# Normalized rows made on ScalarE as x * rstd + shift instead of on VectorE

### What does this kernel compute?

```python
def _layernorm(x, axis=-1, eps=1e-05):
    m = jnp.mean(x, axis=axis, keepdims=True)
    v = jnp.var(x, axis=axis, keepdims=True)
    return (x - m) / jnp.sqrt(v + eps)

x = x + 0.5 * ffn(_layernorm(x))     # 64 routed experts of width 32, top 8, and 2 shared ones of width 256
x = x + mixer(_layernorm(x))         # gated state-space mixer, 4 heads of 64, state 128
x = x + 0.5 * ffn(_layernorm(x))
```

### Which lines change?

The normalized rows leave VectorE's program and enter ScalarE's, in the same slots of the tables. ScalarE computes `Identity(x * rstd + shift)` with one scale and one bias for each row. GpSimd makes `shift = -mean * rstd` with two more small instructions beside the two that make rstd, and ScalarE waits for it. Both routers (16) and mixers (8) are changed.

```diff
@@ scalar_program
+    def normalized(o, b, rstd, shift, sem):
+        for t in range(TPB):
+            last = nc.scalar.activation(o[:, t, :], m.x[:, b, t * D:(t + 1) * D], ACT.Identity,
+                                        bias=shift[:, t:t + 1], scale=rstd[:, t:t + 1])
+        last.then_inc(sem, 1)
+
     def router(r, rel):
+        if rel == STEPS[r]["xn"]:
+            act.wait_ge(*done(s["r_shift"], r))
+            normalized(m.r_xn[:, r % 2, :, :], RUNS[r][1], m.r_rstd[:, r % 2, :], m.r_shift[:, r % 2, :], s["r_xn"])
...
     def mixer(b, rel):
+        if rel == MT["xn"]:
+            act.wait_ge(*done(s["shift"], b))
+            normalized(m.xn, b, m.rstd, m.shift, s["xn"])
@@ vector_program
-        if rel == STEPS[r]["xn"]:
-            dve.wait_ge(*done(s["r_rstd"], r))
-            for t in range(TPB):
-                last = nc.vector.tensor_scalar(m.r_xn[:, p, t, :], x_of(b, t), m.r_moments[:, p, t, 0:1],
-                                               m.r_rstd[:, p, t:t + 1], ALU.subtract, ALU.mult)
-            last.then_inc(s["r_xn"], 1)
...
-        if rel == MT["xn"]:
-            dve.wait_ge(*done(s["rstd"], b))
-            for t in range(TPB):
-                last = nc.vector.tensor_scalar(m.xn[:, t, :], x_of(b, t), m.moments[:, t, 0:1],
-                                               m.rstd[:, t:t + 1], ALU.subtract, ALU.mult)
-            last.then_inc(s["xn"], 1)
@@ pool_program
-    def root(var, moments, out, moments_done, var_done, out_done, n):
-        pool.wait_ge(*done(moments_done, n))
-        nc.gpsimd.tensor_scalar(var, moments, 1.0, EPS, ALU.mult, ALU.add).then_inc(var_done, 1)
-        pool.wait_ge(*done(var_done, n))
-        nc.gpsimd.tensor_tensor(out, var, m.minus_half[:, 0:TPB], ALU.pow).then_inc(out_done, 1)
+    def scale_and_shift(p, moments, n, side):
+
+        var, neg_mean, rstd, shift = p
+        pool.wait_ge(*done(s[side + "moments"], n))
+        nc.gpsimd.tensor_scalar(var, moments[:, :, 1], 1.0, EPS, ALU.mult, ALU.add
+                                ).then_inc(s["r_var" if side else "var_eps"], 1)
+        nc.gpsimd.tensor_scalar(neg_mean, moments[:, :, 0], -1.0, None, ALU.mult).then_inc(s[side + "neg_mean"], 1)
+        pool.wait_ge(*done(s["r_var" if side else "var_eps"], n))
+        nc.gpsimd.tensor_tensor(rstd, var, m.minus_half[:, 0:TPB], ALU.pow).then_inc(s[side + "rstd"], 1)
+        pool.wait_ge(*done(s[side + "neg_mean"], n))
+        pool.wait_ge(*done(s[side + "rstd"], n))
+        nc.gpsimd.tensor_tensor(shift, neg_mean, rstd, ALU.mult).then_inc(s[side + "shift"], 1)
```

More of the change, by code:

```diff
@@ L247, in tensors @@
     m.r_var, m.r_rstd = sb("r_var", [P, 2, TPB]), sb("r_rstd", [P, 2, TPB])
+    m.r_neg_mean, m.r_shift = sb("r_neg_mean", [P, 2, TPB]), sb("r_shift", [P, 2, TPB])
     m.r_xn = sb("r_xn", [P, 2, TPB, D])
@@ L257, in tensors @@
     m.var_eps, m.rstd = sb("var_eps", [P, TPB]), sb("rstd", [P, TPB])
+    m.neg_mean, m.shift = sb("neg_mean", [P, TPB]), sb("shift", [P, TPB])
     m.xn = sb("xn", [P, TPB, D])
@@ L294 @@
     *[f"{bank}_{end}" for bank in "abcd" for end in ("ready", "read")],
-    "r_stats", "r_moments", "r_var", "r_rstd", "r_xn", "r_xT", "xn_hi", "xn_lo", "weights",
+    "r_stats", "r_moments", "r_var", "r_neg_mean", "r_rstd", "r_shift", "r_xn", "r_xT", "xn_hi", "xn_lo", "weights",
     "logits", "peak", "shifted", "probs", "top", "rest", "top_sum", "top_inv", "top_probs", "cwq",
-    "stats", "moments", "var_eps", "rstd", "xn", "xT_hi", "tap0", "tap", "chan",
+    "stats", "moments", "var_eps", "neg_mean", "rstd", "shift", "xn", "xT_hi", "tap0", "tap", "chan",
     "neg_abs", "exp_na", "ln_u", "u", "u_inv", "u_fix", "ln1p", "dt", "dA", "dt_after",
@@ L920, in router @@
         if rel == STEPS[r]["rstd"]:
-            root(m.r_var[:, p, :], m.r_moments[:, p, :, 1], m.r_rstd[:, p, :], s["r_moments"], s["r_var"],
-                 s["r_rstd"], r)
+            scale_and_shift((m.r_var[:, p, :], m.r_neg_mean[:, p, :], m.r_rstd[:, p, :], m.r_shift[:, p, :]),
+                            m.r_moments[:, p, :, :], r, "r_")
         if rel == STEPS[r]["xn_hi"]:
@@ L946, in mixer @@
         if rel == MT["rstd"]:
-            root(m.var_eps[:, :], m.moments[:, :, 1], m.rstd[:, :], s["moments"], s["var_eps"], s["rstd"], b)
+            scale_and_shift((m.var_eps[:, :], m.neg_mean[:, :], m.rstd[:, :], m.shift[:, :]), m.moments, b, "")
         for t in range(TPB):
```

### Where does the old version spend its time?

The page is one execution under the profiler, slowest core; times in us unless marked ns, Lnnn a source line. Parts: engine busy times, 40 slices in busy tenths (PEclk is TensorE's granted clock), DMA queues, the critical chain, the costliest instruction groups (busy, mean ns, idle before and its releaser), DMA issues.

```text
span 760.3 us, 10643 instructions
## 1 busy us (share of the span) xinstructions
PE 721.2 (95%) x3024; PEld 485.7 (64%) x3024; DVE 497.2 (65%) x1273; ACT 422.6 (56%) x737; POOL 257.4 (34%) x412
## 2 busy tenths in 40 slices
PE   6899989998999899989998998999999989999997
PEld 5546656765676567666765775667567756676653
DVE  4256586679486786766766867578768685674432
ACT  4445666566656655754575546645754567444542
POOL 4112053426342353343431534344415252431100
PEclk9999999999999999989999999899999998999999
DMA  7344433232343333332422333434223323344443
GB/s 284 98 137 123 123 87 115 81 97 73 91 108 81 83 84 100 102 90 74 127 65 77 90 103 93 104 71 104 69 77 89 106 86 102 88 109 112 128 138 107
DMA packets 53706, 77.46 MB, mean 102 GB/s; under 512 B 17808, under 2 KB 17936, under 8 KB 53264
## 3 DMA queue, kind: packets, MB, share of 16 engines
q1 hardware_dynamic: 53360, 76.49, 36.6%
q10 hardware_dynamic: 288, 0.29, 0.1%
HBM read 72.51 MB, written 4.19 MB: 101 GB/s over the span
## 4 chain that ended last, share of the span: by engine, by line
PE 76%; ACT 8%; DVE 7%; SPq 3%; DMA 3%; issue 2%; POOL 0%; DVEq 0%; ACTq 0%; POOLq 0%
PE acc_ps L388 29%; PE up_ps L375 8%; PE up_ps L374 8%; PE up_ps L376 8%; PE d_ps L510 4%; DVE r_xn L715 4%; PE b_ps L356 3%; SPq L316 3%; PE acc_ps L392 2%; PE b_ps L407 2%; DMA gates<-gate_rows 2%; DVE hidden L691 2%; PE a_ps L492 1%; PE c_ps L476 1%; PE d_ps L506 1%
## 5 line engine op out<-in xcount | busy, mean ns | idle before, releaser
L388 PE MATMUL acc_ps<-hidden,w 128*128 128x512 f32 x640 | 329.8, 601 | 1.6 <-DVE hidden L691 1.6
L542 ACT ACTIVATE up_ps<-up_ps,small 128x512 f32<-128x512 f32 x256 | 168.1, 662 | 223.3 <-PE up_ps L376 223.0
L691 DVE TENSOR_TENSOR hidden<-up_ps,gates 128x512 f32<-128x512 f32 x256 | 174.0, 686 | 162.4 <-ACT up_ps L542 123.9
L374 PE MATMUL up_ps<-xn_hi,w_hi 128*128 128x512 f32 x320 | 247.1, 772 | 5.2 <-DVE hidden L691 3.3
L375 PE MATMUL up_ps<-xn_lo,w_hi 128*128 128x512 f32 x320 | 128.4, 401 | 0.0
L376 PE MATMUL up_ps<-xn_hi,w_lo 128*128 128x512 f32 x320 | 128.1, 400 | 0.0
L388 PEld LDWEIGHTS acc_ps<-hidden,w 128*128 128x128 f32 x640 | 111.5, 193 | 25.8 <-issue 6.9
L374 PEld LDWEIGHTS up_ps<-xn_hi,w_hi 128*128 128x128 f32 x320 | 61.5, 192 | 85.7 <-issue 61.8
L375 PEld LDWEIGHTS up_ps<-xn_lo,w_hi 128*128 128x128 f32 x320 | 61.7, 193 | 70.9 <-issue 69.7
L376 PEld LDWEIGHTS up_ps<-xn_hi,w_lo 128*128 128x128 f32 x320 | 61.2, 191 | 14.7
L542 ACT ACTIVATE hidden<-up_ps,small 128x512 f32<-128x512 f32 x64 | 43.1, 687 | 26.7 <-PE up_ps L376 25.9
(11 more groups left out here) (180 smaller groups left out, 1105.8 us busy)
## 6 DMA issues: line engine op xcount, KB each, us to landing
gates<-gate_rows SPq DMA_DIRECT2D x1024, 64.0 KB, 2.1
gate_rows<-weights SPq DMA_DIRECT2D x64, 32.0 KB, 1.7
out_x<-x_res SPq DMA_DIRECT2D x8, 256.0 KB, 2.2
x_res<-in_x SPq DMA_DIRECT2D x1, 1536.0 KB, 14.2
w<-in_w SPq DMA_DIRECT2D x1, 1280.0 KB, 10.5
gate_chan<-in_w SPq DMA_DIRECT2D x1, 1024.0 KB, 7.9
x_res<-in_x SPq DMA_DIRECT2D x2, 256.0 KB, 7.2
seg<-in_win SPq DMA_DIRECT2D x1, 386.0 KB, 11.0
```

Source lines behind the costliest of these rows:

```text
L374: nc.tensor.matmul(o, wh, m.xn_hi[:, r % 2, :], start=True, stop=False)
L388: nc.tensor.matmul(m.acc_ps[:, :], m.w2[:, k * P:(k + 1) * P], m.hidden[:, n % RING, :], start=k == 0, stop=k == BLOCKS - 1).then_inc(s["d ...
L542: nc.scalar.activation(o if is_routed(n) else m.hidden[:, n % RING, :], o, ACT.Silu, bias=m.small[:, C_B1 + block_of(n):C_B1 + block_of(n) ...
L691: nc.vector.tensor_tensor(m.hidden[:, n % RING, :], m.up_ps[n % UP_BANKS][:, :], m.gates[:, g % GATE_RING, :], ALU.mult).then_inc(s["gated ...
```

### How long did it take before?

| | before |
|---|---|
| time, median of 3 runs | 762.88 us (758.94 to 764.84) |
| profiled execution, its own time | 762.33 us |
| its span | 760.3 us |
| TensorE matmuls busy | 721.2 us, 95% |
| VectorE busy | 497.2 us, 65% |
| ScalarE busy | 422.6 us, 56% |
| GpSimd busy | 257.4 us, 34% |
| chain that ended last | PE 76%, ACT 8%, DVE 7% |
| share of `r_xn` (L715) in that chain | 4% |

### Faster or slower?

Run time went down by 2.5%.

| | before | after |
|---|---|---|
| time, median | 760.91 us (758.18 to 764.84, 4 runs) | 742.59 us (742.23 to 743.73, 4 runs) |
| profiled execution, its span | 760.3 us | 740.9 us |
| TensorE busy | 721.2 us | 713.8 us |
| TensorE idle (span less busy) | 39.1 us | 27.1 us |

The ratio of the changed kernel's time to that of the kernel before is 0.9747 (95% interval 0.9708 to 0.9786), and the medians of the table lie 18.3 us apart. Between the two profiled executions 12.0 us of TensorE's idle time are gone, and its matmuls, the same 3024 of them, take 7.4 us less.

A forecast was written before the change was run, and what follows sets the result against it. TensorE was taken to bound the kernel, busy 690.21 of the 720 us between 40 and 760 us. 762.9 less 18 of waits and 10 of lost clock gave about 735 us, range 722 to 752.

The forecast's parts named there:

- the 3.48 us of four pieces: At the router in the timeline, VectorE begins the four pieces at 321.80 us and needs 3.48 us for them.
- TensorE's largest wait is the one before the transposes of the routers' rows: TensorE's largest wait by far: nine times before the transposes of a router's normalized rows, 24.1 us in all.
- Shift (`-mean * rstd`, made by GpSimd) is there 0.5 us after rstd: Two added small GpSimd instructions, priced by one of 0.19 us, put shift some 0.5 us after rstd, near 321.0.
- four ScalarE pieces take 1.3 us: ScalarE's scale-and-bias over 512 columns takes 0.79 us; four of 128 columns were estimated at 1.3 us.
- TensorE has only just arrived: At the router's transposes, rows ready near 322.5 us instead of 325.3, when TensorE has only just arrived.
- The late start of VectorE's pieces behind other work: VectorE has rstd at 320.5 us but begins the four pieces only at 321.80, behind other work of the slot.
- ScalarE's later silus are absorbed by the three `up_ps` banks: ScalarE's later silus start up to 3 us late, which the three banks should absorb.
- VectorE is freed at the same time: VectorE is freed while ScalarE's later silus start up to 3 us late; no size of its own given.
- Of 24.1 us of waits before the transposes about 18 go: TensorE's waits before the routers' transposes: about 18 of 24.1 us go, subtracted from the time in full.
- About 10 us of lost clock come back: TensorE's lower granted clock, mostly behind these waits by estimate: about 10 of some 14 us lost come back.
- ScalarE's waits for shift could stall TensorE and turn the sign: ScalarE waits in 24 places, stalling TensorE 1.5 us where moments come late; near 772 us; slower by over 1%: 0.04.

### Why was the prediction right in direction and too large in size?

The forecast was 735 us, in a range from 722 to 752 us; the changed kernel took 742.59 us, where the kernel before took 760.91.

**Main cause.** VectorE made the normalized rows in four instructions, and at eight of the 16 routers (those of runs 3, 5, 6, 8, 9, 11, 12 and 14) these ran beside GpSimd's products of 128x512. There each piece was held until the GpSimd instruction beside it ended: four took 3.4 to 3.5 us instead of 1.1 to 1.5. TensorE stood 2.3 to 3.2 us for the rows, VectorE's next gate product (hidden values times gates) came late, and behind five of the eight waits the granted clock fell (0.66 or 0.83 over ten microseconds, 1.00 behind the other three). ScalarE, beside the same products, makes the rows in 1.65 us. With the products left out for all batches but the first, the kernel before took 739.04 us with the rows still on VectorE, and the changed kernel 740.65: the collision is the cost that the change avoids. The forecast took the 3.48 us of four pieces as it stood in the trace and did not ask what made them so long; it was right about the wait without its cause.

The Trainium skill, "SBUF — State Buffer", section "Who interferes with whom", says that a VectorE instruction in a two-port mode, which `tensor_scalar` can take, and a GpSimd instruction exclude each other for their whole length, while ScalarE waits for neither. The trace agrees for VectorE and ScalarE: a VectorE piece takes 336 ns at the shortest and up to 1078 ns beside GpSimd products of 1.04 us, and ScalarE's piece stays between 478 and 497 ns everywhere.

Point by point:

- *TensorE's largest wait is the one before the transposes of the routers' rows, 24.1 us in nine places.* Right for the eight later places: with the rows of these eight routers alone moved to ScalarE, the kernel took 739.99 us (ratio 0.9720), all of the gain. The ninth, at the start of the kernel, became longer.
- *Shift (`-mean * rstd`, made by GpSimd) is there 0.5 us after rstd, four ScalarE pieces take 1.3 us, and TensorE has only just arrived.* Shift held: the negated mean lets rstd begin 0.19 us later (0.46 instead of 0.27 us behind the start of the variance step), and shift ends 0.35 us after rstd, 0.54 in sum. But the pieces take 1.65 us: an instruction of 128 columns is 482 ns, more than a quarter of one of 512 columns (0.79 us). TensorE still waits about 0.5 to 0.6 us at each of the eight. The late start of VectorE's pieces behind other work, which the forecast also named, was worth little: with the products left out TensorE stood 1.16 us at four routers, and the move to ScalarE then won nothing. The Trainium skill, "ScalarE: Activation LUTs", section "What ACT_TABLE_LOAD costs", prices an ACTIVATE with two per-partition operands at 186 + 2 x 93 + 0.833 x 128 ns, which as an estimate is 479 ns; the trace agrees with its 482 ns.
- *ScalarE's later silus are absorbed by the three `up_ps` banks, and VectorE is freed at the same time.* Right, and by one run the freed VectorE is the larger part of the gain. With the whole change in place but VectorE still making the same rows for nobody, the kernel took 755.02 us (ratio 0.9901): TensorE then waited 8.5 us for gate products, where it waits 2.5 in the changed kernel.
- *Of 24.1 us of waits before the transposes about 18 go.* This is the step that failed: it took the waits that vanish as time won. At the eight routers 17.5 of 22.0 us went, but the first wait of the kernel, where VectorE's four pieces had taken 1.11 us and ScalarE's take 1.65, grew from 2.06 to 3.92 us, so the waits named fell by 15.6 us, to 8.5, and TensorE's idle time by only 12.0. At four routers TensorE now runs up to the next thing that is late, `cwq`, a router's last step on GpSimd, at the end of the queue of products: 4.1 us in five places instead of 0.7 in one. Waits on the convolution taps and on `dx_after`, steps of the mixers on VectorE and GpSimd, took 3.1 us more. With the products left out of the changed kernel the wait for `cwq` fell to 0.7 us.
- *About 10 us of lost clock come back.* TensorE's matmuls became 7.4 us shorter, and that this comes near is partly luck, for two errors offset each other. From 40 to 740 us the granted clock rose from 0.98 to 1.00: all of the loss there came back, where the forecast had 10 of 14 us. But in the first 40 us it fell from 0.96 to 0.87, which is 0.09 x 40 = 3.6 us of full speed lost. Why it fell there is not shown. The longer first wait may be the reason; but in the kernel before without the products of the later batches, whose first 40 us are the same program, it was 0.83, with a first wait of 2.4 us.
- *ScalarE's waits for shift could stall TensorE and turn the sign.* The waits for shift came, 30.1 us in 18 places, but TensorE's only listed wait on a silu was one of 1.6 us (0.7 in the kernel before).

So both terms were of the right kind and too large: 18 was 12.0 and 10 was 7.4, together 19.4 us between the profiled executions and 18.3 between the medians, where 28 was forecast.

### What carries over to other kernels?

When one VectorE instruction has a short and a long duration for the same shape, look at what GpSimd does at that moment before blaming VectorE's load: here the engine was busy 65% of the time, and eight collisions made the difference. Moving the few instructions that collide where TensorE waits for them was enough; the other sixteen places could have stayed, even the mixers' rows, whose pieces are held as well (median 649 ns) but which nobody waits for. Count a removed wait only down to the next thing that is late behind it, and count what the held engine owes to others.

### What did the hardware show beyond that?

The same wait did not always cost clock. In the kernel before, TensorE stood 3.16 us for a router's rows near 179 us and 3.17 us near 325 us, and the matmuls right behind the first ran at full speed:

```profile
179.52 1.02 PE L388 MATMUL acc_ps<-hidden,w 128*128 128x512 f32 x2
...
326.31 1.92 PE L388 MATMUL acc_ps<-hidden,w 128*128 128x512 f32 x2
```

The granted clock of the ten microseconds from 170 us is 1.00, and still 1.00 from 179 to 189 us; that of the ten from 322 us is 0.66, a mix of the levels 2.4 and 1.2 GHz. Of the four waits of 2.3 us, two were followed by a lower clock (0.83 in the ten microseconds from 399 and from 549 us) and two were not. After the change the granted clock is 1.00 from 40 to 740 us, and runs agree within 1.5 us, where the kernel before spread over 6.7 us in its 4 runs. Over 13 further runs of the kernel before, the time is longer where the granted clock of the whole execution is lower: 758.25 us at 0.985, 766.8 us at 0.970.
